# One group's probabilities in two joined buffers, new scheduling priorities, and unread products in the tail of an attention and feed-forward kernel

## The diff under test

Group 5 of the last pair takes buffers 0 and 1, which lie side by side in one tensor now, as one buffer. The table of biases and the bias on changing ScalarE's function are replaced, and biases per group are added. Behind the last output product, TensorE fills each gap that the scheduler expects to be over 1 us with products of the unit matrix into an accumulator that nobody reads any more: one for each 220 ns of the gap less 700 ns. The rest of the arithmetic is the same.

```diff
 BUFFER = {0: 0, 1: 1, 2: 0, 3: 1, 4: 2, 5: 3, 6: 2, 7: 3}
+JOINED = (LAST, 5)
+
+def buffers_of(p, g):
+    return (0, 1) if (p, g) == JOINED else (BUFFER[g],)
...
-HOLD = {"PE": 50, "ACT": -500}
+HOLD = {"PE": 50, "ACT": 100}
...
-LEAN = {"ycopy": -1000, "S": -300, "turn0": -75, ("pcopy", "DVE"): 100, "e1": 300, "turn1": -150, "P": -150,
...
+LEAN = {"ycopy": -300, "S": -300, "turn0": -75, ("pcopy", "DVE"): -100, "e1": -150, "turn1": 75, "P": -600,
...
+        ("start", "X"): -150, ("end", "tcopy"): 75, ("scale", 0): 400, ("F", 5): -200, ("max", 6): -100,
...
-def group_before(p, g):
-
-    for q, b in reversed(SEQUENCE[:PLACE[(p, g)]]):
-        if BUFFER[b] == BUFFER[g]:
-            return q, b
-    return None
+def groups_before(p, g):
+
+    found = []
+    for buffer in buffers_of(p, g):
+        users = [pg for pg in SEQUENCE[:PLACE[(p, g)]] if buffer in buffers_of(*pg)]
+        found += users[-1:]
+    return found
...
-                if group_before(p, g):
-                    q, b = group_before(p, g)
-                    after.append(("T", q, b, units_of(b)[-1]))
+                after += [("T", q, b, units_of(b)[-1]) for q, b in groups_before(p, g)]
...
             lean = LEAN.get((phase, it[0]), LEAN.get(it[0], 0))
+            if it[0] in ATTENTION:
+                lean += LEAN.get((it[0], it[2]), 0)
...
+PASTIME = {}
+_last = ORDERS["PE"].index([_it for _it in ORDERS["PE"] if _it[0] == "O"][-1])
+for _a, _b in zip(ORDERS["PE"][_last:], ORDERS["PE"][_last + 1:]):
+    _gap = ENDS[_b] - STEPS[_b].ns - ENDS[_a]
+    if _gap > 1000:
+        PASTIME[_b] = int((_gap - 700) / 220)
...
-        probs = [sb(f"probs{k}", [P, sum(2 * (GT * g + t + 1) * P for t in range(GT))]) for k, g in enumerate(longest)]
+        probs_at = [0]
+        for g in longest:
+            probs_at.append(probs_at[-1] + sum(2 * (GT * g + t + 1) * P for t in range(GT)))
+        probs = sb("probs", [P, probs_at[-1]])
...
                 for it in ORDERS["PE"]:
+                    if it in PASTIME:
+                        pe.wait_ge(y_copied, len(SEQUENCE))
+                        for _ in range(PASTIME[it]):
+                            pe.matmul(y_ps[:, 0:P], ident[:, :], ident[:, :], start=True, stop=True)
```

More of the change, by code:

```diff
@@ new lines @@
+LEAN = {"ycopy": -300, "S": -300, "turn0": -75, ("pcopy", "DVE"): -100, "e1": -150, "turn1": 75, "P": -600,
+        "silu": -75, "tc0": 300, "sum": -600, "F": -600, "X": 600, "prod": 300, "ln0a": 75, "q1": -300, "O": -150,
+        "D": -75, "fin0": 300, "fin1": -600, "exp": -1000, "N": -75, "C": 150, "T": -75, "vcopy": -150,
+        "add": -600, "q0": 75, "tc1": -150, "pcopy": 300, "max": -300, "tcopy": -150, ("start", "vcopy"): 75,
+        ("end", "scale"): 150, ("start", "pcopy"): -300, ("start", "C"): -1000, ("start", "P"): -150, "R": -1000,
+        ("end", "P"): 75, ("end", "T"): -150, ("start", "scale"): -150, ("end", "V"): -600,
+        ("start", "ycopy"): -75, ("end", "M"): 150, "ln1b": 300, ("start", "V"): 75, ("start", "N"): 150,
+        ("start", "O"): -150, ("start", "S"): -300, ("start", "F"): 300, ("start", "max"): -300,
+        ("start", "R"): -300, ("end", "exp"): -1000, "ln1a": 150, ("start", "exp"): -1000, ("end", "F"): -1000,
+        ("start", "X"): -150, ("end", "tcopy"): 75, ("scale", 0): 400, ("F", 5): -200, ("max", 6): -100,
+        ("N", 1): 400, ("exp", 4): -100, ("scale", 5): -100, ("V", 0): -100, ("add", 1): 400, ("N", 3): 200,
+        "scale": 300, ("exp", 3): 400, ("vcopy", 0): 100, "up": -150, ("tcopy", 2): -200, ("add", 7): 400,
+        ("max", 1): 100, ("scale", 4): 100, ("max", 0): 200, ("ycopy", 7): -400, ("F", 6): 400, ("F", 1): -400,
+        ("V", 1): -100, ("exp", 5): 400, ("ycopy", 0): 200, ("N", 2): -200, ("ycopy", 4): -100, ("exp", 2): 400,
+        ("scale", 1): 100, ("add", 5): 200, "ln0b": -150, ("O", 7): -100, ("scale", 3): -100, ("O", 4): 100,
+        ("ycopy", 6): -200, ("S", 3): -100, ("O", 0): 100, ("N", 7): -400, ("ycopy", 2): -100, ("end", "R"): -75,
+        ("start", "tcopy"): 150, ("pcopy", "k"): -200, ("T", 7): 100, ("scale", 2): -200, ("O", 5): 100,
+        ("O", 1): 100, ("exp", 1): 200, ("add", 3): -200, ("exp", 6): -200, ("end", "max"): -300,
+        ("scale", 7): 200, ("tcopy", 0): -200, ("tcopy", 6): 200, ("F", 4): -400, ("add", 6): -100,
[4 rows of a table added]
@@ L556, in block_kernel, with probs_of @@
         stored = [sem(f"stored{k}") for k in range(2)]
[L558 to L562, removed]
+        def probs_of(p, g, t, h, a, m, rows=slice(0, P)):
+            buffer = buffers_of(p, g)[0]
+            tiles_of = [GT * (g if (p, g) == JOINED else longest[buffer]) + k + 1 for k in range(GT)]
+            at = probs_at[buffer] + (2 * sum(tiles_of[:t]) + h * tiles_of[t]) * P + a
+            return probs[rows, at:at + m]
         def keys(p, rows, a, m):
@@ L720, in scale_rows @@
                     for h in range(2):
-                        row = probs_of(g, t, h, a, m)
+                        row = probs_of(p, g, t, h, a, m)
                         by = scales[:, g, t, h, c:c + 1] if n_chunks(g) > 1 else inverse[:, g, t, h:h + 1]
@@ L793, in exp_chunk @@
                 a, m = chunk(GT * g + t, c)
-                act.activation(probs_of(g, t, h, a, m), banks[bank_of(use, h)][:, 0:m], ACT.Exp,
+                act.activation(probs_of(p, g, t, h, a, m), banks[bank_of(use, h)][:, 0:m], ACT.Exp,
                                bias=negmax[:, g, t, h, c:c + 1], scale=1.0,
@@ L1081, in turn @@
                                 ins = pe.transpose(banks[bank_of(it, half)][:, at:at + HEAD],
-                                                   probs_of(g, t, h, j * P, P, rows), ident[rows, rows])
+                                                   probs_of(p, g, t, h, j * P, P, rows), ident[rows, rows])
                             at += HEAD
```

## What the kernel has to compute

```python
latent = x @ w_kv_down
k, v = split(latent @ w_kv_up)            # 16 heads x 64 each
q = x @ w_q
att = softmax(causal(q @ k.T / 8))        # 2048 x 2048 for each head
x = layernorm(x + (att @ v) @ w_out)
gate, up = fp4(x) @ fp4(w_gate).T, fp4(x) @ fp4(w_up).T
x = layernorm(x + fp4(silu(gate) * up) @ fp4(w_down).T)
# fp4: per block of 16, scale = max|x| / 6, round to {0, .5, 1, 1.5, 2, 3, 4, 6} * scale
```

## The kernel as it stood

| | |
|---|---|
| median of 3 runs | 890.79 us (890.26 to 892.75) |
| profiled execution | 890.9 us, span 889.1 us |
| TensorE busy (PE) | 855.1 us, 96% |
| VectorE busy (DVE) | 679.0 us, 76% |
| ScalarE busy (ACT) | 674.2 us, 76% |
| GpSimd busy (POOL) | 454.4 us, 51% |

### Its profile

How to read it: one execution, slowest core, us unless ns; L and a number is a source line. 1 busy time by engine, 2 the same in 40 slices (tenths; PEclk the granted TensorE clock), 3 DMA queues, 4 the chain that set the end, 5 groups by cost and what they waited for, 6 DMA issues and landing times.

```text
span 889.1 us, 25238 instructions
## 1 busy us (share of the span) xinstructions
PE 855.1 (96%) x10041; PEld 559.2 (63%) x10041; DVE 679.0 (76%) x1395; ACT 674.2 (76%) x1991; POOL 454.4 (51%) x816
## 2 busy tenths in 40 slices
PE   9999999999999999999999999999999999998964
PEld 5476567765776567665776566656776565766743
DVE  4897766796779966787668766797758889797883
ACT  4888887688768887688768887687768888777542
POOL 1274684407941297348440296307952666618623
PEclk9999999999999999999999999999999999999986
DMA  3000000000000000000000000000000000000000
GB/s 101 7 6 2 2 2 1 14 2 2 2 14 2 1 2 3 14 1 1 3 14 1 2 2 3 14 1 2 2 4 2 2 2 1 8 2 8 7 13 18
DMA packets 10115, 6.46 MB, mean 7 GB/s; under 512 B 784, under 2 KB 10000, under 8 KB 10000
## 3 DMA queue, kind: packets, MB, share of 16 engines
q1 hardware_dynamic: 10000, 4.85, 1.9%
HBM read 3.75 MB, written 1.05 MB: 5 GB/s over the span
## 4 chain that ended last, share of the span: by engine, by line
PE 88%; DVE 5%; POOL 3%; ACT 2%; issue 1%; POOLq 0%; ACTq 0%; DVEq 0%
PE ring L1056 28%; PE y_ps L1099 25%; PE ring L1081 17%; PE ring L1026 7%; PE ring L1113 3%; PE ring L1038 3%; ACT probs L794 2%; DVE negmax L885 1%; PE ring L1197 1%; PE ring L1177 1%; POOL probs L723 1%; PE ring L1185 1%; PE ring L1064 1%; POOL rstd L727 1%; POOL x_lat L737 1%
## 5 line engine op out<-in xcount | busy, mean ns | idle before, releaser
L794 ACT ACTIVATE probs<-ring,negmax 128x512 f32<-128x512 f32 (+3 forms) x640 | 389.0, 631 | 62.6 <-DVE negmax L888 52.0
L723 POOL TENSOR_SCALAR probs<-probs,scales 128x512 f32<-128x512 f32 (+3 forms) x576 | 359.9, 650 | 2.5
L888 DVE TENSOR_REDUCE negmax<-ring 128x1 f32<-128x512 f32 (+3 forms) x568 | 303.0, 599 | 23.6 <-PE ring L1056 20.6
L1056 PE MATMUL ring<-k_low,qT 64*128 64x512 f32 (+3 forms) x896 | 211.2, 576 | 3.4 <-ACT probs L794 1.7
L876 DVE COPY turned<-ring 128x512 f32<-128x512 f32 (+1 forms) x287 | 171.5, 652 | 47.6 <-PE ring L1081 47.4
L1099 PE MATMUL y_ps<-turned,v_low 128*64 128x256 f32 (+1 forms) x1664 | 197.2, 375 | 0.0
L1081 PE MATMUL ring<-ident,probs 64*128 64x64 f32 x4352 | 160.3, 225 | 6.7 <-issue 4.1
L1081 PEld LDWEIGHTS ring<-ident,probs 64*128 64x128 f32 x4352 | 147.6, 139 | 22.5 <-issue 17.3
L767 ACT COPY turned<-ring 128x512 f32<-128x512 f32 (+1 forms) x289 | 144.0, 573 | 17.5 <-PE ring L1081 17.1
L703 POOL TENSOR_TENSOR rowsum<-factor,rowsum 128x8 f32<-128x8 f32 (+2 forms) x48 | 10.4, 216 | 277.3 <-ACT factor L803 277.1
L1099 PEld LDWEIGHTS y_ps<-turned,v_low 128*64 128x64 f32 x1664 | 112.3, 137 | 54.5 <-issue 9.5
(11 more groups left out here) (111 smaller groups left out, 695.9 us busy)
## 6 DMA issues: line engine op xcount, KB each, us to landing
resid<-in_L_attn_x_dram SPq DMA_DIRECT2D x2, 512.0 KB, 4.7
out_dram<-ffn SPq DMA_DIRECT2D x8, 128.0 KB, 1.8
w_qp<-in_L_attn_w_q_dram SPq DMA_DIRECT2D x8, 64.0 KB, 2.4
w_kp<-in_L_attn_w_kv_up_dram SPq DMA_DIRECT2D x8, 64.0 KB, 2.7
w_vp<-in_L_attn_w_kv_up_dram SPq DMA_DIRECT2D x8, 64.0 KB, 2.6
w_op<-in_L_attn_w_out_dram SPq DMA_DIRECT2D x8, 64.0 KB, 2.1
ffn<-in_L_ffn_w_down_dram SPq DMA_DIRECT2D x1, 176.0 KB, 2.5
ffn<-in_L_ffn_w_gate_dram SPq DMA_DIRECT2D x1, 128.0 KB, 2.5
```

Source lines behind the costliest of these rows:

```text
L723: pool.tensor_scalar(row, row, by, 1.0, ALU.mult, ALU.mult).then_inc(rows_scaled, 1)
L794: act.activation(probs_of(g, t, h, a, m), banks[bank_of(use, h)][:, 0:m], ACT.Exp, bias=negmax[:, g, t, h, c:c + 1], scale=1.0, accum_out= ...
L888: ins = dve.tensor_reduce(negmax[:, g, t, h, c:c + 1], banks[bank_of(use, h)][:, 0:m], AX.X, ALU.max, negate=True)
L1056: ins = pe.matmul(into[h][:, 0:m], qT[rows, i * P:(i + 1) * P], keys(p, rows, a, m), start=True, stop=not end)
```

## Timing with the edit

Change in run time: +0.31%.

| | before | after |
|---|---|---|
| median | 890.69 us (18 runs, 889.95 to 892.75) | 893.87 us (18 runs, 891.47 to 895.37) |
| ratio | | 1.0031, 95% interval 1.0023 to 1.0039 |
| profiled execution | 890.9 us, span 889.1 us | 895.37 us, span 893.5 us |

The account below looks back on a forecast made before the run. TensorE, 96% busy, bounds the kernel until attention ends, then a serial chain of VectorE quantisation, GpSimd steps and small TensorE products. 890.8 - 2.1 - 2 - 5 + 1 = about 883 us, range 875 to 891.

Parts of the forecast that it names:

- The new priorities reorder the whole program; I give this nothing, with 3 us either way.: Whole program: new priorities reorder it, but TensorE has hardly any idle time before 800 us; counted 0, 3 us either way.
- The strongest way to the other side: Middle: feed-forward and attention work obstruct each other, filler delays products on the chain; 895 us; chance of slower 0.12.
- 2.1 us of idle and 2 us from an earlier last chain.: Tail: joined buffer lets group 5's scores start earlier; 2.08 us TensorE idle, some 2 us from earlier last feed-forward chain.
- About 5 us for the clock, less 1.: After the last output product: unread products prevent slow transposes, down and up products, about 5 us; 1 us off for delays.

## Looking back

### Why the prediction was wrong

The prediction was 883.0 us (875 to 891), faster; the kernel takes 893.87 us, 0.3% slower than before.

**The main cause.** In the new order one step of the feed-forward weights' quantisation, a VectorE scaling of 128x48 numbers that takes 0.24 us in the kernel before, starts at 261.57 us while GpSimd has a row of scalings ahead of it. It is held until that row is over and takes 8.32 us. VectorE's row maxima, ScalarE's exponentials and TensorE's products wait behind it. TensorE stands 7.62 us and comes back at a lower clock (0.68 from 270 to 280 us); the products with the values slip 9.8 to 10 us and never catch up. With only that and the next three steps of this quantisation moved past the row, the kernel took 884.67 us, 9.2 us less than the changed kernel and inside the predicted range. With the scaling alone moved it took 888.1 us, because a two-input step then took 4.23 us under the same row in place of 0.95; with a reduction that only copies the 48 maxima put in the scaling's place (the division by 6 and the floor left out), that one took 0.20 us beside the same row. GpSimd's row itself was moved in no run; that it is what holds VectorE is read from the ends, which coincide with the row's (269.89 against 269.86 us), and from the kinds of instruction. So the loss is the hold, which the new order brought about; the rest of the new order costs nothing over the whole.

**"The new priorities reorder the whole program; I give this nothing, with 3 us either way."** This is the step that failed. TensorE's 98 to 99% busy time in the middle says that its products can't be done sooner. It does not say that a new order can't open a hole: the turning waits for the exponentials and these for the maxima, and one VectorE instruction of 8.32 us became a TensorE gap of 7.62 us. Little idle time was read as nothing to lose, where it only meant nothing to gain; the true size was a loss of 9.2 us, against 3 us allowed either way. What could be read beforehand was in the trace of before: VectorE instructions of one shape with unequal durations where GpSimd was busy, such as L956, which takes 0.17 us mostly and 0.67 to 0.79 us three times, once at 823.12, beside a GpSimd product of 1.38 us that started at 822.50. It showed holds of 0.6 us at most; a hold of a whole row was not to be seen in it.

**"The strongest way to the other side": 895 us, by TensorE changing between kinds of work more often and by filler delaying products.** The time was close by luck, the mechanism was another. With the quantisation moved and the rest of the new order kept, TensorE is mostly only 0.4 to 0.7 us behind before over 200 us of the middle and the whole is 5.9 us faster, so there is no room for 895 us by the order alone; what the changes cost by themselves was not measured. No run shows that the filler costs.

**"2.1 us of idle and 2 us from an earlier last chain."** Group 5's scores do go ahead of group 7's turning, as predicted, and TensorE's wait of 2.08 us for the scaled rows is gone, but the last output product comes later, not earlier: at 848.68 us in the stall-free kernel with the filler, against 842.13 before. The new order puts more of the feed-forward work of the groups before ahead of it and so leaves less behind it. Without stall and without filler the kernel gains 890.6 - 884.45 = 6.2 us, where I had 4.1. But as far as the traces show, most of this is not what the term stood for: in that kernel the last group's transposes and down products run at full clock (0.85 and 0.83 us), while before they took 1.51 and 1.29 on the last chain. Where the filler keeps the clock up in both orders, the new order and the buffer gain 0.3 us or less (884.67 against 884.96). How much of it is the joined buffer and how much the biases was not tried; without either of them the scheduler lays out another program.

**"About 5 us for the clock, less 1."** The mechanism is right: with gaps on TensorE in the tail the clock falls, six transposes take 1.51 us in place of 0.85, and the unread products prevent it. Added alone to the kernel before they save 6.0 us (884.96 against 890.92), where I had 4. But the term was added to the others as if it were independent. In the new order without the stall the clock falls over the products of the group before the last, which the last chain does not wait for, and is back for the last group; there the filler saves nothing (884.67 with, 884.45 without). In the changed kernel with its stall, with the same tail, the clock stays low over the last group too, and the filler saves 2.9 us. Why it came back in one and not in the other stays open.

**The sum.** Measured: 5.9 us gained by order, buffer and filler together (890.6 against 884.67), and 9.2 us lost to the hold (884.67 against 893.87). Predicted: 7.8 us gained, nothing lost. Without the hold the forecast would have been off by 1.7 us, and that partly by luck: the filler alone gives 6.0 us where I had 4, order and buffer on top of it 0.3 us or less where I had 4.1.

### What to carry to other kernels

When a reordering is judged, list the pairs of instructions on VectorE and GpSimd that can hold each other up, and look in the old trace for one shape with two durations; where GpSimd works in long rows, keep VectorE work that others wait behind clear of them, or use a form that is not held (here a reduction). A program in which TensorE is 98% busy has little room to get faster by order and more room to get slower (here 0.3 us against 9.2). Savings that act on the same tail (a better order, a kept clock) are not added: find which slow products the last chain waits for in the new order, and try each part alone. The filler alone, a few lines, gives as much here as the whole change would without its stall.

### What the runs showed of the hardware

- A VectorE instruction was held not for one GpSimd instruction but for a whole row of them. From 261.57 to 269.89 us GpSimd ended one 128x128 scaling, ran another and all twelve of the next group, each starting some 25 ns before the one in front ended, and the held instruction ended only 0.04 us after the last; with the scaling moved ahead, the two-input step under the same row took 4.23 us in place of 0.95. The Trainium skill, page "SBUF — State Buffer", section "Who interferes with whom", says that VectorE in a two-port mode, or with two SBUF inputs beside a GpSimd instruction that reads SBUF, contends for a port pair that both engines share, and that the later one fully blocks until the first finishes; it names the scaling among the forms that can contend and the reduction as one that on this chip never does. The runs agree on the kinds (8.32 us against 0.20 us in the same place). On the length the measurement differs and decides: the wait was for thirteen GpSimd instructions, not one.
- It does not always happen. In before the same scaling started at 258.69, in the middle of a row of twelve (253.53 to 261.35), and took 0.24 us: it ended 0.04 us after the one GpSimd scaling that ran when it began (258.20 to 258.89). Moved ahead in the changed kernel it took 0.50 us, and again ended 0.04 us after one GpSimd scaling (259.61 to 260.09). The other held instructions of the traces of before and after lose 1.2 us at most. What decides between a short and a whole-row hold stays open. It may also differ from run to run: the five runs with the reduction in the scaling's place spread from 885.15 to 888.36 us, with a mean granted clock of 0.999 in the fastest and 0.996 in the profiled one, while the four with all four steps moved lie within 1.1 us.
- The granted clock fell to its lower level (1.2 GHz) inside the attention too, during a TensorE gap of 7.6 us (granted 0.52 from 266 to 268 us and 0.50 to 270), and 24 products with the values took 4.39 us where 2.60 is usual (the same 24 took 2.60 with the scaling step moved ahead). So this gap cost more than its length: 7.6 us, 1.8 us for these products and 0.4 us for the turning ahead of them, 9.8 us in all. Against the kernel with the four steps moved, in which TensorE stands 0.9 us in the same stretch, it is 8.9 us.
